# Group statistics two images ahead in the output product, shift columns on ScalarE, and the weight preparation divided anew

**Profiler page.** How to read it: one execution, slowest core, us unless ns; L and a number is a source line. 1 busy time by engine, 2 the same in 40 slices (tenths; PEclk the granted TensorE clock), 3 DMA queues, 4 the chain that set the end, 5 groups by cost and what they waited for, 6 DMA issues and landing times.

```text
span 1951.4 us, 25621 instructions
## 1 busy us (share of the span) xinstructions
PE 1888.9 (97%) x9963; PEld 979.2 (50%) x9963; DVE 1297.6 (66%) x2466; ACT 874.0 (45%) x1114; POOL 642.3 (33%) x398
## 2 busy tenths in 40 slices
PE   7699999999999999999999999999999999999999
PEld 4354545445454554545445454454545545454454
DVE  8775775757667575775757667575775757667563
ACT  4353453535435253453535535254453534535252
POOL 3323433143341323433043341323433143341330
PEclk9799999999999999999999999999999999999999
DMA  5025162341525324162341524324162351524224
GB/s 194 0 47 133 38 130 87 65 151 22 119 76 96 121 44 125 49 130 87 66 151 22 119 76 91 125 44 116 57 125 92 65 151 23 119 76 86 87 44 108
DMA packets 350841, 173.66 MB, mean 89 GB/s; under 512 B 274920, under 2 KB 340480, under 8 KB 350720
## 3 DMA queue, kind: packets, MB, share of 16 engines
q1 hardware_dynamic: 350672, 172.02, 35.4%
q10 hardware_dynamic: 48, 0.01, 0.0%
HBM read 71.32 MB, written 33.55 MB: 54 GB/s over the span
## 4 chain that ended last, share of the span: by engine, by line
PE 84%; DVE 11%; issue 3%; POOL 1%; ACT 0%; DMA 0%; DVEq 0%; ACTq 0%
PE bank L917 28%; PE bank L919 28%; PE bank L918 28%; DVE mid L657 3%; DVE st L548 2%; DVE hb L663 2%; DVE top L631 1%; PE bank L1004 1%; DVE tmp L671 0%; DVE tmp L677 0%; DVE tmp L680 0%; POOL top L323 0%; POOL top L321 0%; POOL top L319 0%; DVE mv L556 0%
## 5 line engine op out<-in xcount | busy, mean ns | idle before, releaser
L917 PE MATMUL bank<-pth,uu 128*128 128x512 f16 x1024 | 388.3, 379 | 0.0
L919 PE MATMUL bank<-pth,uu 128*128 128x512 f16 x1024 | 388.3, 379 | 0.0
L918 PE MATMUL bank<-ptl,uu 128*128 128x512 f16 x1024 | 388.3, 379 | 0.0
L917 PE MATMUL bank<-xh,top 128*128 128x512 f16 x896 | 339.9, 379 | 0.7
L919 PE MATMUL bank<-xh,top 128*128 128x512 f16 x896 | 339.8, 379 | 0.0
L918 PE MATMUL bank<-xl,top 128*128 128x512 f16 x896 | 339.8, 379 | 0.0
L917 PE MATMUL bank<-bh,xh 128*128 128x257 f16 x896 | 246.1, 275 | 33.2 <-DVE mid L657 30.5
L317 POOL TENSOR_TENSOR top<-top 128x512 f32<-128x512 f32 x32 | 63.8, 1995 | 640.1 <-ACT top L362 640.1
L919 PE MATMUL bank<-bh,xl 128*128 128x257 f16 x896 | 245.3, 274 | 0.0
L918 PE MATMUL bank<-bl,xh 128*128 128x257 f16 x896 | 245.1, 274 | 0.0
L711 DVE SCALAR_TENSOR_TENSOR mid<-tmp,rsc,mid 128x1024 f16<-128x1024 f32 x128 | 179.0, 1408 | 49.2 <-ACT mid L436 49.2
(11 more groups left out here) (149 smaller groups left out, 2793.8 us busy)
## 6 DMA issues: line engine op xcount, KB each, us to landing
ob<-in_x SPq DMA_DIRECT2D x128, 256.0 KB, 3.9
out<-ob SPq DMA_DIRECT2D x128, 256.0 KB, 2.5
xs<-in_x SPq DMA_DIRECT2D x15, 2048.0 KB, 8.2
pth<-in_L_conv_qkv_w SPq DMA_DIRECT2D x8, 256.0 KB, 4.8
xs<-in_x SPq DMA_DIRECT2D x4, 512.0 KB, 7.9
pth<-mid SPq DMA_TRANSPOSE x128, 3.3
ptl<-mid SPq DMA_TRANSPOSE x128, 3.3
ptl<-in_L_conv_proj_w SPq DMA_DIRECT2D x1, 1024.0 KB, 10.6
```

The source lines that it names most:

```text
L917: mm(dst, wh, mh, start=(start and k == 0), stop=False, skip_group_check=True)
L918: mm(dst, wh, ml, start=False, stop=False, skip_group_check=True)
L919: ins = mm(dst, wl, mh, start=False, stop=(stop and k == n - 1), skip_group_check=True)
```

**Starting point.**

| what | before |
|---|---|
| time, median of 3 runs | 1954.09 us |
| the profiled execution's own time | 1953.34 us |
| its span in the trace | 1951.4 us |
| TensorE busy | 1888.9 us (97%) |
| VectorE busy | 1297.6 us (66%) |
| ScalarE busy | 874.0 us (45%) |
| GpSimd busy | 642.3 us (33%) |
| granted TensorE clock, mean of the span | 0.992 of full |
| chain that ended last: TensorE / VectorE | 84% / 11% |

**Reference program.**

```python
def _group_norm(x, gamma, beta):            # 32 groups of 16 channels
    xg = x.reshape(b, G, c // G * h * w)
    mu = jnp.mean(xg, axis=-1, keepdims=True)
    var = jnp.var(xg, axis=-1, keepdims=True)
    xn = ((xg - mu) / jnp.sqrt(var + EPS)).reshape(b, c, h, w)
    return xn * gamma[None, :, None, None] + beta[None, :, None, None]

hn = _group_norm(x, gamma, beta)
qkv = jnp.einsum('bchw,oc->bohw', hn, qkv_w) + qkv_b[None, :, None, None]
q, k, v = jnp.split(qkv, 3, axis=1)         # each then (b, h*w, c)
attn = jax.nn.softmax(jnp.einsum('bnc,bmc->bnm', q, k) * scale, axis=-1)
out = jnp.einsum('bnm,bmc->bnc', attn, v)
out = jnp.einsum('bchw,oc->bohw', out, proj_w) + proj_b[None, :, None, None]
return x + out
```

**Modification.**

- For the second image and later ones, the group statistics are taken one image earlier: the load of image b+2 is issued after the transposes of image b, its statistics are computed on VectorE behind output tile 5 of image b, and the rest of its normalization is computed in t and after u of image b+1.
- The shift columns (`u_shift`) are computed on ScalarE, after the high part of their pair.
- In the prologue the sums of A and B go from VectorE to GpSimd, and the sums of the first x go from GpSimd to VectorE. The first statistics stand earlier. The scaling and splitting of B is done during the first t product. A is held in other buffers.

```diff
-        at32 = tmp[:, 7:11, :]
-        af = tmp[:, 0:4, :].rearrange("p a n -> p (a n)").rearrange("p (k s n) -> p k s n", k=2, n=CH)
+        at32 = ob
+        af = mid[:, 8 * BW:8 * BW + 8 * CH].rearrange("p (k s n) -> p k s n", k=2, n=CH)
...
+                def image(n):
+                    if n < NB:
+                        wait(sp_eng, xf_done, CT, (None, n - 1), CT)
+                        sp_eng.dma_start(xs[:, :, :], x_d[n]).then_inc(x_in, 16)
+
+                if b[1] == 0:
+                    image(1)
...
+                if b[1] == 0:
+                    sp_eng.wait_ge(a_split, 10)
...
+                image(b[1] + 2)
...
-            x_sums(b0, 0)
-            x_sums(b0, 1)
+            l11, l12, l21, l22 = (at32[:, 0:2, 0:CH], at32[:, 2:4, 0:CH], at32[:, 0:2, CH:C], at32[:, 2:4, CH:C])
+            pool.wait_ge(at_read, CT)
+            g.tensor_tensor(af[:, :, 0, :], l21, l22, ALU.add).then_inc(a_sums, 1)
+            g.tensor_tensor(af[:, :, 2, :], l11, l21, ALU.subtract).then_inc(a_sums, 1)
+            pool.wait_ge(a_sums, 1)
+            g.tensor_tensor(af[:, :, 1, :], af[:, :, 0, :], l11, ALU.subtract).then_inc(a_sums, 1)
+            pool.wait_ge(a_sums, 3)
+            g.tensor_tensor(af[:, :, 3, :], l12, af[:, :, 1, :], ALU.subtract).then_inc(a_sums, 1)
             pool.wait_ge(bm_ready, 1)
             g.partition_all_reduce(bmr[:, :], bm[:, :], P, bass.bass_isa.ReduceOp.absmax).then_inc(bsmax, 1)
+            m11, m12, m21, m22 = (bt32[:, 0:2, 0, :], bt32[:, 2:4, 0, :], bt32[:, 0:2, 1, :], bt32[:, 2:4, 1, :])
+            pool.wait_ge(b_sums, 2)
+            g.tensor_tensor(bs[:, :, 0, :], m21, m22, ALU.add).then_inc(b_sums, 1)
+            g.tensor_tensor(bs[:, :, 2, :], m11, m21, ALU.subtract).then_inc(b_sums, 1)
+            pool.wait_ge(b_sums, 3)
+            g.tensor_tensor(bs[:, :, 1, :], bs[:, :, 0, :], m11, ALU.subtract).then_inc(b_sums, 1)
+            pool.wait_ge(b_sums, 5)
+            g.tensor_tensor(bs[:, :, 3, :], m12, bs[:, :, 1, :], ALU.subtract).then_inc(b_sums, 1)
...
+            def u_shift(b, j):
+                wait(act, ev["u_act"], PER["u_act"], b, 2 * j + 2)
+                wait(act, ev["u_dve"], PER["u_dve"], b, 5 * j + 5)
+                a.activation(hb[:, :, j], uf(j)[:, :, 0, CH], ACT.Identity, bias=k2[:, 0:1],
+                             scale=k1[:, 0:1]).then_inc(u_h, 1)
...
-            act.wait_ge(a_sums, 5)
-            a_high(0)
             act.wait_ge(rs_ready, 1)
             x_norm(b0, 0)
+            act.wait_ge(a_sums, 4)
+            act.wait_ge(a_scale, 1)
+            a_high(0)
             x_norm(b0, 1)
             x_high(b0, 0, 0)
+            x_high(b0, 0, 1)
             x_high(b0, 1, 0)
+            x_high(b0, 1, 1)
             a_high(1)
-            x_high(b0, 0, 1)
-            x_high(b0, 1, 1)
...
+            def b_high():
+                act.wait_ge(b_sums, 6)
...
                 t_first(b, 1)
+                if b[1] == 0:
+                    b_high()
...
                 u_first(b, 1)
                 u_high(b, 0)
+                u_shift(b, 0)
                 u_c11(b, 1)
                 t_high(b, 1, 1)
...
-            def u_shift(b, j):
-                wait(dve, ev["u_act"], PER["u_act"], b, 2 * j + 2)
-                wait(dve, ev["u_dve"], PER["u_dve"], b, 5 * j + 5)
-                v.tensor_scalar(hb[:, :, j], uf(j)[:, :, 0, CH], k1[:, 0:1], k2[:, 0:1], ALU.mult, ALU.add).then_inc(u_h, 1)
...
+            for o in range(3):
+                bias_tiles(o)
+            for i in range(2 * CT):
+                stats(b0, i)
+            norm_a(b0)
+            bias_tiles(3)
             link(v.tensor_tensor(prod[:, :], b_q, b_k, ALU.mult))
             v.tensor_reduce(prod1[:, :], prod[:, :], axis=AX.X, op=ALU.add).then_inc(vec_ready, 1)
+            norm_b(b0)
...
-            for i in range(2 * CT):
-                stats(b0, i)
-            norm_a(b0)
+            norm_c(b0)
...
-            norm_b(b0)
...
+            def x_sums(p):
+                f = xf(p)
+                wait(dve, xf_done, CT, b0, 2 * p + 2)
+                v.tensor_tensor(f[:, 5, :], f[:, 2, :], f[:, 3, :], ALU.subtract).then_inc(x_sum, 1)
+                wait(dve, x_sum, 8, b0, 4 * p + 1)
+                v.tensor_tensor(f[:, 3, :], f[:, 3, :], f[:, 0, :], ALU.subtract).then_inc(x_sum, 1)
...
+            x_sums(0)
             a_low(0)
+            x_sums(1)
+            x_low(b0, 0, 0)
+            x_low(b0, 0, 1)
+            x_low(b0, 1, 0)
+            x_low(b0, 1, 1)
+            a_low(1)
...
-            x_low(b0, 0, 0)
-            x_low(b0, 1, 0)
-            x_low(b0, 0, 1)
-            x_low(b0, 1, 1)
-            a_low(1)
...
-            dve.wait_ge(b_sums, 2)
-            v.tensor_tensor(bs[:, :, 0, :], m21, m22, ALU.add).then_inc(b_sums, 1)
-            v.tensor_tensor(bs[:, :, 2, :], m11, m21, ALU.subtract).then_inc(b_sums, 1)
...
+            def b_scale():
+                dve.wait_ge(bsmax, 1)
+                link(v.tensor_scalar(s0[:, 1:3], bmr[:, :], 1e-30, None, ALU.max))
...
+                v.tensor_scalar(flat, flat, sc[:, 1:2], None, ALU.mult).then_inc(b_sums, 1)
+                v.tensor_scalar(bt32[:, :, 0, CH], gw[:, :], sc[:, 2:3], None, ALU.mult).then_inc(b_sums, 1)
...
+
+            def out_shift():
                 dve.wait_ge(vo_full, 1)
...
                 bn = nxt(b)
-                for k in range(5):
+                first = b[1] == 0
+                for k in range(3):
                     t_part(b, 0, k)
+                if first:
+                    b_scale()
+                t_part(b, 0, 3)
+                t_part(b, 0, 4)
+                if not first and not last:
+                    norm_b(bn)
                 t_low(b, 0, 0)
                 for k in range(3):
                     t_part(b, 1, k)
-                if b[1] == 0:
+                if first:
                     b_low()
                 t_part(b, 1, 3)
                 t_part(b, 1, 4)
+                if first:
+                    out_shift()
...
                 for j in range(UJ):
                     for k in range(5):
                         u_part(b, j, k)
-                    u_shift(b, j)
                     if j < 2:
                         t_low(b, 1, j)
-                    elif not last:
-                        for i in range(2):
-                            stats(bn, 2 * (j - 2) + i)
+                if not first and not last:
+                    norm_c(bn)
                 for j in range(SJ):
                     s_part(b, j, 0)
-                    if j == 0 and not last:
-                        for i in range(4, 2 * CT):
+                    if j == 0 and first:
+                        for i in range(2 * CT):
                             stats(bn, i)
                         norm_a(bn)
...
-                    if not last:
+                    if first:
                         if j == 2:
...
                     if not last and 1 <= i < 5:
                         x_low(bn, (i - 1) % 2, (i - 1) // 2)
                     out_part(b, i)
+                    if b[1] + 2 < NB and i == CT + 1:
+                        for k in range(2 * CT):
+                            stats(nxt(bn), k)
+                        norm_a(nxt(bn))
...
                 pe.wait_ge(wqk_in[o], 32)
+                if o == CT - 1:
+                    group_means(b0)
                 for t in range(CT):
+                    if o == CT - 1 and t == 2:
+                        group_vars(b0)
...
             pe.wait_ge(vec_ready, 3)
+            wait(pe, stat_step, STATS, b0, 7)
...
-            group_means(b0)
-            group_vars(b0)
...
-            pe.wait_ge(vo_ready, 1)
-            for t in range(CT):
-                ins = mm(ps_vb[:, t:t + 1], vec[:, 2, t * P:t * P + P], ones[:, 0:1], start=True, stop=True)
-            ins.then_inc(vo_full, 1)
-
...
                 wait(pe, xlo_done, 4, b, 4)
+                if not first and not last:
+                    group_means(bn)
                 for r in range(TR):
                     if first:
                         pe.wait_ge(a_split, 5 * (r + 1))
                     t_row(b, r)
+                    if first and r == 0:
+                        pe.wait_ge(vo_ready, 1)
+                        for t in range(CT):
+                            ins = mm(ps_vb[:, t:t + 1], vec[:, 2, t * P:t * P + P], ones[:, 0:1], start=True, stop=True)
+                        ins.then_inc(vo_full, 1)
+                if not first and not last:
+                    group_vars(bn)
...
                     s_pair(b, j)
-                    if j == 1 and not last:
+                    if first and j == 1:
```

More of the change, by code:

```diff
@@ L178, in attention_block_kernel @@
         vrow_in, vcol_full, gm_ready, gmax = sem("vrow_in"), sem("vcol_full"), sem("gm_ready"), sem("gmax")
-        a_max, b_max = sem("a_max"), sem("b_max")
+        a_max, b_max, a_scale = sem("a_max"), sem("b_max"), sem("a_scale")
```

(54 more changed lines are left out.)

**After the run.** About level: a run takes 0.43% less time than it did.

The changed kernel takes 1944.61 us (median of five runs, 1944.13 to 1947.71) against 1954.09 us before. By the medians it is faster by 9.5 us; the ratio of the means is 0.9957, 95% interval 0.9942 to 0.9971. The median lies 0.6 us above the upper end of the forecast range. The five times lie in two groups, three at 1944.1 to 1944.6 us and two at 1947.5 to 1947.7 us.

A forecast was written before the change was run, and what follows sets the result against it. Outside the prologue TensorE was taken to bound the kernel, broken only by short waits in u. 1954.1 us less 15 (u) and 7 (prologue) gave 1932 us; the forecast was 1933 us, range 1924 to 1944.

The forecast's parts named there:

- VectorE's late evictions of u make TensorE wait: In u, three of four pairs per image have one wait for VectorE's eviction: 30.5 us over 47 waits.
- the shift's 1.06 us ahead of pair 1's subtraction (of a low part of t) was what made pair 1 late: In u, shift on ScalarE gives pair 1 its evictions about 1 us earlier, so its 0.7 us wait should go.
- pair 2 would gain 0.25 us: In u, pair 2 gains at most about 0.4 us from the shift's move; 0.25 us was taken.
- The reservation made with it: In u, pair 2 gains less than 0.4 us where its low-part subtraction then waits for ScalarE's high part.
- the statistics' new place changes nothing by itself: Statistics move from slots where TensorE wasn't waiting to the output product, with room on VectorE: no change by itself.
- the prologue would give 7 us: In the prologue, 7 us expected of TensorE's 17.2 us of waits: 9.8 for x's low part, 7.4 for ScalarE's first eviction.
- The 3.20 us read for one on GpSimd: In the prologue, the last step of GpSimd's sum chains takes 3.20 us; a VectorE sum that size takes 0.60 us.
- its danger: Prologue GpSimd chains hold the first image 8 us, low-part subtraction still pins u evictions: 1962 us; chance of slower 0.06.
- the steady part: In u, pairs 1 and 2 together give 0.95 us for each of 16 images: 15 us.

**Why the prediction had the direction right and the size wrong.**

The measured time is 1944.6 us; 1933 us was forecast, with 1944 us as the upper end. The gain of 9.5 us has this cause: the second to the fifteenth image are each 0.51 us shorter, 7.2 of the 8.7 us by which the trace's span shrank. Moving the shift column (the extra column of u that VectorE had scaled) to ScalarE is the larger part: put back alone it costs 0.29 us an image. Moving the group statistics of the third and later images is the other: put back alone they cost 0.16 us. In the names used here t, u, s and o are an image's four products, and u is done in four pairs, 0 to 3.

- **That VectorE's late evictions of u make TensorE wait** was right: after the first image's first s pair all 45 waits of TensorE that the profile of the changed kernel lists are of this kind, 25.7 us in all.
- **That the shift's 1.06 us ahead of pair 1's subtraction (of a low part of t) was what made pair 1 late**, so that its wait of 0.7 us an image would go, was the step that failed. Most of the shift's duration was itself a wait: it began 0.23 us into a GpSimd sum and ended as that sum ended. Without the shift, the subtraction runs into the GpSimd sum and takes 2.85 us instead of 1.75. Pair 1's wait went from 0.79 to 0.72 us. With GpSimd's four sums there cut to 16 of 512 columns it is gone, and an image takes 115.98 instead of 116.80 us. With the sums cut and the shift back on VectorE, the shift takes 0.29 us and pair 1 starts 0.17 us late, which pair 2's wait for ScalarE takes up: u grows by 0.02 us.
- The page "SBUF — State Buffer" of the Trainium skill, section "SBUF: two separate sides", says that GpSimd and a VectorE instruction with two SBUF inputs take turns on a shared port pair, whole instructions at a time. The trace agrees: 1.75 and 1.27 us apart, 2.85 and 2.67 us when they meet.
- **That pair 2 would gain 0.25 us** was too much: it gained 0.05 us (0.71 to 0.66 in image 2). The reservation made with it, that the subtraction then waits for ScalarE's high part, is what happened, for 0.36 us. With the high part moved ahead of an eviction on ScalarE, besides the short sums, pair 2's listed wait goes too, and an image takes 115.42 us.
- **That the statistics' new place changes nothing by itself** was wrong, in favour of the change. The small matmuls of the statistics cost TensorE 0.14 us at each of two places, together 0.3 us of s before; shift and statistics together, ahead of s's first evictions, cost another 0.2 us. s fell from 36.76 to 36.26 us. The 0.3 us did not vanish: t and o rose by 0.13 and 0.14 us, since the small matmuls now stand at the borders. But the one ahead of u lies in a wait that comes anyway (pair 0's wait went from 0.47 to 0.34 us).
- **That the prologue would give 7 us** was the other failure: the second image starts 1.4 us earlier. It rested on moving sums between the engines: those of x to VectorE, those of the weight products A and B to GpSimd. The sums of x on VectorE take 0.7 us each, as hoped. The 3.20 us read for one on GpSimd was again mostly a wait: the first sum of that chain took 1.28 us. But the sums of A that GpSimd got in exchange stand behind an all-reduce, and GpSimd let 6.75 us pass between the two. ScalarE's list then has the high part of A ahead of the second half of x, so the low part of x still came at 55 us. With the sums put ahead of the all-reduce t starts 3.7 us earlier. In the changed kernel u of the first image nevertheless began 3.6 us earlier than before, because t got shorter; eight statistics instructions in a row in s then cost 2.2 us of it. The prediction had named as its danger a GpSimd chain that holds the first image, together with the subtraction still pinning the evictions of u. Both came in part; it had priced the chain at 8 us and the outcome as unlikely. It had no row for the pause, though the trace of the kernel before held one, 8.69 us ahead of the first all-reduce.

Worked out, the steady part is 0.51 instead of 0.95 us an image (7.2 instead of 15 us), and the prologue 1.4 instead of 7 us. Of the 0.51 us only about 0.14 came where it was forecast, in u by the shift's new place; the rest came in s and from the statistics, which the forecast had at nothing. That about half of the steady gain appeared is therefore in part luck.

What is open: in three of the profiled variants (the shift alone back on VectorE; the sums of A ahead of the all-reduce; short sums with ScalarE's high part ahead) image 1 is 2 to 3 us longer than in the others, with the granted clock at half for longer at the start of u and again in s. It comes with t starting at 51.4 us as well as at 54.9, and what decides it was not tried. That the two groups of the changed kernel's times, about 3 us apart, are the same thing is only a guess, as the trace is of one execution, of the lower group.

**What to carry to other kernels.**

Before an instruction's duration is counted as what its removal frees, compare it with its own shortest one (here 0.29 against 1.06 us): the excess is a wait, and whatever comes next inherits it. Ask for each queue what the instruction behind the removed one would wait for, on every engine. When work goes to GpSimd, look at what kind of instruction stands ahead of it there, because the gap between two kinds may be longer than the work.

**What the hardware showed that I had not expected.**

- A VectorE instruction on 128x2 elements took 0.29 us alone and up to 1.19 us beside a GpSimd sum.
- At the start of the first u the granted clock of TensorE stood at half (1.2 GHz) for a while, after TensorE had waited twice: 2.67 and 3.84 us in the changed kernel (granted 0.60 over the first 4 us of u), 3.07 and 5.12 us with the sums of A put ahead of the all-reduce (0.50).
